# One table-lookup group fewer, one gathered group more, in a recommendation tower on eight cores

## The chip, the cores and the metric

The kernel runs on the 8 cores of one Trainium2 chip. Each core takes 256 of the 2048 rows of the batch and nothing is exchanged between cores. The metric is the device time in microseconds (us) of the slowest core.

## The reference

```
e  = stack([tbl_f[ids[:, f]] for f in 40 fields], axis=1)       # 2048 x 40 x 32, f32
z  = einsum('bke,kef,bkf->bk', e[:, I], W, e[:, J])             # 780 pairs i < j, W is 780 x 32 x 32
h  = concatenate([z, dense_ctx], axis=1)                        # 780 + 16 columns
h  = relu(h @ W_top1 + b_top1)                                  # 512
h  = relu(h @ W_top2 + b_top2)                                  # 256
y  = h @ W_top3                                                 # 1
```

Of the 40 tables, 14 have 1000 rows and 6 have 1250. The other 20 have 12,500 or 125,000 rows. Everything is f32.

## The kernel before, in words

**Groups.** The 40 fields are put in 10 groups of four, so a group's embeddings for 256 rows fill one 128x256 tile, `emb[:, n, :]`. `KIND = "HHHGHGGHGG"` says how each group is fetched. An H group is looked up: its small tables lie in SBUF (`table`) in chunks of 128 rows, VectorE (one `tensor_scalar`, L838) or ScalarE (two `activation`s, L781 and L785) makes a 128x1024 one-hot matrix for a chunk, and TensorE multiplies table chunk by one-hot (`look_up`, L629, 8 matmul instructions a chunk) into PSUM. The five H groups have 8, 8, 8, 10 and 10 chunks. A ring of 8 one-hot buffers is freed by `hot_used`, which every look-up raises by one. A G group is gathered: GpSimd issues 8 indirect DMAs of 32 batch rows times 4 fields (L593, 16 KB each), and VectorE turns the result with one 128x256 transpose (L863). Gathers are numbered from 0 to 39 here, 8 to a group, in group order.

**Units.** The 780 pairs are put in 50 units of four PSUM tiles each. Per unit TensorE multiplies weights by embeddings (`fill_two`, L642, two units at a time, 16 matmul instructions), VectorE multiplies the result by the other embeddings (`product`, L855, 128x1024), and TensorE sums over the 32 dimensions (`drain_units`, L690, two units at a time, 8 instructions of 512 columns) into the bank `z_ps`. After 16 units ScalarE copies `z_ps` out as two blocks of `z` and clears it. Units 48 and 49 make up the last, seventh block, and are drained by L699. The first unit that needs group 3 is unit 2; groups 4, 5, 6, 7, 8 and 9 are first needed by units 8, 12, 16, 22, 32 and 40. The weights' ring in PSUM (`t_ps`) holds three units.

**The top.** Layer 1 (`layer1`, L719) adds, for each of 4 quarters of the 512 outputs, the 7 blocks of `z` and, as an eighth piece with 16 rows, the dense features. Quarters 0 and 2 can be worked on between units, quarters 1 and 3 only after the last fill. Layers 2 and 3 (L734, L740) end the kernel.

**Order.** A planner in the kernel file (class `Plan`) works out one order for all engines from its own constants, and the engines then run through that order, held only by semaphores. Each engine issues in order. Of the constants, which are in a unit of their own, `GATHER_EVERY = 4.2`, `GATHER_LANDS = 10` and `START = 15` say when the planner takes a G group to be there: `START + GATHER_EVERY * (8 * (i + 1) - 1) + GATHER_LANDS` for the i-th. `ONE_HOT = 1.95` and `ONE_HOT_ACT = 5.2` decide which engine makes a one-hot. A fill is not put ahead of the time at which its group is due; drains and layer 1 pieces are put there instead. As soon as a G group is due, its transpose comes ahead of VectorE's next one-hot.

**Pace of the gathers.** On GpSimd every gather is followed by a memset of a scratch tile of 480 columns (L597), and some gathers first wait for a number of products (`GATHER_PACE`), the number that the plan has done 8 of its units before the gather's due time.

**Loads.** SyncE issues, in this order: the ids of the gathers; ids, tables of the H groups with the first weights in between; the dense rows, the rest of the weights, `w1` and `w2`.

Of the kernel before, what the change touches and what calls it, by code (L numbers as in the profile page):

```python
# [29 lines left out]
KIND = "HHHGHGGHGG"  # L30
# [58 lines left out]
LAST = UNITS // ROUND * ROUND  # L89
BLOCK_STARTS = [*range(0, UNITS, ROUND)]  # L90
BLOCK_ENDS = [*BLOCK_STARTS[1:], UNITS]
ZBLOCKS = 2 * (LAST // ROUND) + 1
assert UNITS - LAST == 2
# [82 lines left out]
GATHER_EVERY, GATHER_BEHIND, GATHER_LANDS = 4.2, 8, 10  # L176
START = 15

LATER_HALF = 0.9

PAUSE = 480
# [8 lines left out]
ONE_HOT, ONE_HOT_ACT, PRODUCT, COPY, COPY2 = 1.95, 5.2, 2.75, 1.1, 1.6  # L190


def load_order():

    loads = [("first", 0, 4 * P * FIRST)]
    pieces = [("weights", p, 4 * P * (PIECE_ENDS[p] - (PIECE_ENDS[p - 1] if p else 0))) for p in range(PIECES)]
    for g in range(HOT_GROUPS):
        if g >= FIRST_GROUPS:
            loads.append(pieces.pop(0))
        loads.append(("hot_ids", g, IDS_BYTES))  # L200
        loads.append(("table", g, TABLE_BYTES * CHUNKS[g]))
# [23 lines left out]
class Plan:  # L225


    def __init__(self):
# [18 lines left out]
        self.layer1 = {m: ["dense", *range(ZBLOCKS)] for m in QUARTERS}  # L247
# [116 lines left out]
    def take(self, start, step):  # L364
# [103 lines left out]

GATHER_PACE = []
# [6 lines left out]
def tower(nc, ids, hot_ids, consts, hot_tables, dense_w, tables, weights, w1, w2, out):  # L476
    with ExitStack() as ctx:
# [20 lines left out]
        dense_sb = sb("dense_sb", [DENSE, ROWS + H1])  # L498
        dense, w1_dense = dense_sb[:, 0:ROWS], dense_sb[:, ROWS:]
# [84 lines left out]
        def _(pool):  # L584
# [3 lines left out]
            for i in range(COLD_GROUPS):  # L588
                for t in range(GATHERS):
                    j = GATHERS * i + t  # L590
                    if GATHER_PACE[j] and GATHER_PACE[j] != GATHER_PACE[j - 1]:
                        pool.wait_ge(p_ready, GATHER_PACE[j])
# [4 lines left out]
                    done = nc.gpsimd.memset(pause[:, :], 0.0)  # L597
                    if j:
                        done._wait_ge(paused, j)
                    done.then_inc(paused, 1)  # L600

        @block.tensor
        def _(pe):
# [80 lines left out]
            def drain_units(u):  # L684
# [10 lines left out]
                else:  # L695
                    pe.wait_ge(p_ready, u + 2)
# [7 lines left out]
            def layer1(k, m, groups_out):  # L704
# [5 lines left out]
                if (k, m) == _layer1[0]:  # L710
                    pe.wait_ge(w1_loaded, 16)
                    pe.wait_ge(dense_loaded, 16)
                if k == "dense":
                    pair = w1_dense[:, P * m:P * (m + 1)], dense
                else:
                    pair = w1_sb[:, k, P * m:P * (m + 1)], z[:, k, :]
                    if (k, m) in FIRST_OF_Z:
                        pe.wait_ge(z_out, FIRST_OF_Z.index((k, m)) + 1)
                done = nc.tensor.matmul(h1_ps[m], *pair, start=((k, m) == FIRST_LATE),  # L719
# [258 lines left out]
```

## Time and profile before

| what | value |
|---|---|
| time, median of 3 runs | 120.48 us (119.96 to 120.58) |
| the profiled execution's own time | 120.63 us |
| its span, first to last instruction, slowest core (core 2) | 119.1 us |
| spans of the 8 cores | 117.3 to 119.1 us |
| granted TensorE clock, every core | 1.0 of full speed |
| busy, core 2: TensorE matmul | 106.9 us (90%) |
| VectorE | 85.9 us (72%) |
| GpSimd | 62.8 us (53%) |
| ScalarE | 47.5 us (40%) |
| DMA | 13.37 MB |

The profile is of one execution; its own time is 1.5 us more than its span. A matmul counts as busy while it waits inside the pipeline, so TensorE's share is an upper bound of its work. VectorE's rows show gaps plainly, with what ended each of them.

### The profile page before, as it was taken

The numbers are of one execution on the slowest core, as the hardware profiler recorded it, in microseconds if no ns is written. First come the engines' busy times: TensorE is split into PE (matmuls) and PEld (weight loads), VectorE is DVE, ScalarE is ACT, GpSimd is POOL, SyncE is SP. The second block draws the span as 40 slices with busy tenths as digits, with TensorE's granted clock in tenths as the row PEclk, the third lists the DMA queues.
The fourth block names the chain that finished last, engine by engine and source line by source line (L and its number), as shares of the span: only waits on it lengthen the run. The fifth ranks groups of instructions, "written<-read, shape, count | busy, mean of one in ns | idle before, by whom it ended". The sixth has DMA issues, their size and how long they took to land.

```text
span 119.1 us, 2497 instructions; the slowest of 8 cores (117.3 to 119.1 us)
## 1 busy us (share of the span) xinstructions
PE 106.9 (90%) x1060; PEld 55.2 (46%) x1060; DVE 85.9 (72%) x85; ACT 47.5 (40%) x55; POOL 62.8 (53%) x85
## 2 busy tenths in 40 slices
PE   4938876768999878999999999999999999999993
PEld 3825221225463234554543554543344453588870
DVE  0079999977999579897798989888998987000200
ACT  4077533959999499993820000003000001200212
POOL 0698998988578985878888688730000000000000
DMA  1799999999999982100000000000000000000000
GB/s 47 195 326 338 355 268 233 308 320 395 284 286 325 285 297 98 21 11 6 11 11 11 8 9 17 11 6 0 6 0 0 0 0 6 0 0 0 0 0 0
DMA packets 3917, 13.37 MB, mean 112 GB/s; under 512 B 1073, under 2 KB 1842, under 8 KB 3522
## 3 DMA queue, kind: packets, MB, share of 16 engines
q1 hardware_dynamic: 2624, 12.55, 32.9%
q0 software_dynamic: 1280, 0.66, 3.7%
q8 instruction: 8, 0.13, 0.4%
q14 instruction: 3, 0.02, 0.1%
q10 hardware_dynamic: 2, 0.00, 0.0%
HBM read 13.21 MB, written 0.00 MB: 111 GB/s over the span
## 4 chain that ended last, share of the span: by engine, by line
PE 72%; DMA 14%; issue 5%; DVE 5%; ACT 1%; POOL 1%; SPq 1%; POOLq 0%
PE t_ps L642 23%; PE z_ps L690 16%; PE t_ps L629 11%; DMA gathered<-tbl,rows 8%; PE turn_bank L719 7%; PE t_ps L719 6%; DMA table<-hot_tables 6%; PE turn_bank L629 3%; DVE prod L855 3%; PE t_ps L734 3%; DVE one_hots L838 1%; PE t_ps L740 1%; PE z_ps L699 1%; POOL gathered L593 1%; POOL pause L597 0%
## 5 line engine op out<-in xcount | busy, mean ns | idle before, releaser
L855 DVE TENSOR_TENSOR prod<-t_ps,emb 128x1024 f32<-128x1024 f32 x50 | 58.1, 1216 | 6.4 <-PE t_ps L642 6.1
L593 POOL DMA_INDIRECT gathered<-tbl,rows x40 | 41.4, 1034 | 13.1 <-issue 6.7
L642 PE MATMUL t_ps<-emb,w_sb 32*128 32x256 f32 (+1 forms) x400 | 35.7, 400 | 2.5 <-ACT emb L766 1.6
L642 PEld LDWEIGHTS t_ps<-emb,w_sb 32*128 32x128 f32 (+1 forms) x400 | 23.4, 184 | 17.7 <-issue 11.4
L838 DVE TENSOR_SCALAR one_hots<-hot_idx,first 128x1024 f32<-128x1024 int32 x27 | 25.3, 1001 | 5.3 <-DMA hot_idx<-hot_ids 5.3
L690 PE MATMUL z_ps<-prod,consts_sb 128*32 128x512 f32 x192 | 24.8, 600 | 0.0
L597 POOL MEMSET pause<- 128x480 f32 x40 | 21.0, 525 | 0.0
L781 ACT ACTIVATE one_hots<-hot_idx,first 128x1024 f32<-128x1024 int32 x17 | 19.4, 1139 | 3.7 <-DMA hot_idx<-hot_ids 3.7
L785 ACT ACTIVATE one_hots<-one_hots,first 128x1024 f32<-128x1024 f32 x17 | 19.5, 1150 | 0.6
L791 ACT COPY z<-z_ps 128x512 f32<-128x512 f32 (+1 forms) x4 | 2.1, 532 | 42.4 <-PE z_ps L690 40.3
L629 PE MATMUL t_ps<-one_hots,table 128*32 128x256 f32 x192 | 13.3, 386 | 5.6 <-issue 3.6
L629 PE MATMUL turn_bank<-one_hots,table 128*32 128x256 f32 x160 | 12.1, 387 | 0.4 <-issue 0.3
L629 PEld LDWEIGHTS t_ps<-one_hots,table 128*32 128x32 f32 x192 | 5.0, 109 | 13.7 <-issue 8.4
L870 DVE TENSOR_SCALAR h<-t_ps,consts_sb 128x256 f32<-128x256 f32 x2 | 0.9, 480 | 11.9 <-PE t_ps L719 11.9
L719 PE MATMUL turn_bank<-z,w_sb 128*128 128x256 f32 x28 | 8.5, 409 | 0.0
L690 PEld LDWEIGHTS z_ps<-prod,consts_sb 128*32 128x32 f32 x192 | 4.7, 108 | 7.8 <-issue 4.9
L719 PEld LDWEIGHTS turn_bank<-z,w_sb 128*128 128x128 f32 x28 | 4.7, 189 | 6.6 <-issue 6.3
L629 PEld LDWEIGHTS turn_bank<-one_hots,table 128*32 128x32 f32 x160 | 3.9, 108 | 8.1 <-issue 6.4
L719 PE MATMUL t_ps<-z,w_sb 128*128 128x256 f32 x28 | 6.9, 386 | 0.0
L719 PEld LDWEIGHTS t_ps<-z,w_sb 128*128 128x128 f32 x28 | 5.2, 190 | 1.4 <-issue 0.7
L608 PE MATMUL z_ps<-blank 128*128 128x256 f32 x8 | 3.1, 528 | 1.6 <-DVE blank L874 1.6
L863 DVE STREAM_TRANSPOSE emb<-gathered 128x256 f32<-128x256 f32 x5 | 2.2, 437 | 2.7 <-DMA gathered<-tbl,rows 2.7
(28 smaller groups left out, 29.1 us busy)
## 6 DMA issues: line engine op xcount, KB each, us to landing
hot_idx<-hot_ids SPq DMA_DIRECT2D x5, 512.0 KB, 5.2
w_sb<-w SPq DMA_DIRECT2D x1, 1792.0 KB
w_sb<-weights SPq DMA_DIRECT2D x1, 1664.0 KB
table<-hot_tables SPq DMA_DIRECT2D x3, 512.0 KB, 6.9
w_sb<-weights SPq DMA_DIRECT2D x1, 1536.0 KB
table<-hot_tables SPq DMA_DIRECT2D x2, 640.0 KB
w_sb<-weights SPq DMA_DIRECT2D x1, 896.0 KB
gathered<-tbl,rows POOLq DMA_INDIRECT x40
```

The costliest lines, as they stand in the source:

```text
L593: nc.gpsimd.indirect_dma_start(gathered[:, i, t, :], None, tables[i], bass.IndirectOffsetOnAxis(ap=rows[:, j:j + 1], axis=0),).then_inc(ga ...
L597: done = nc.gpsimd.memset(pause[:, :], 0.0)
L608: nc.tensor.matmul(half, blank[:, 0:P], blank[:, :], start=True, stop=True)
L629: last = nc.tensor.matmul(into[DIM * q:DIM * (q + 1), :], table[:, col:col + DIM], one_hots[:, k % HOT_RING, q, :], start=(n < FIRST_GROUP ...
L642: return nc.tensor.matmul(t_ps[:, s % T_RING, j, :], w_sb[rows, col:col + P], emb[rows, f // PER, :], start=True, stop=True)
L690: last = nc.tensor.matmul(z_ps[DIM * c:DIM * (c + 1), :, :], sel[:, r, :], prod[:, (u + c // 2) % PROD_RING, 2 * (c % 2):2 * (c % 2) + 2, ...
L719: done = nc.tensor.matmul(h1_ps[m], *pair, start=((k, m) == FIRST_LATE), stop=((k, m) == LAST_OF_QUARTER[m]), skip_group_check=True)
L734: last = nc.tensor.matmul(t_ps[:, s2 % T_RING, 2 * m, :], w2_sb[:, k, P * m:P * (m + 1)], h1[:, k, :], start=(k == 0), stop=(k == M1 - 1))
L781: done = nc.scalar.activation(here, hot_idx[:, g, :], ACT.Abs, bias=row_number[:, c:c + 1], scale=-1.0)
L785: done = nc.scalar.activation(here, here, ACT.Relu, bias=one, scale=-1.0)
L838: done = nc.vector.tensor_scalar(one_hots[:, k % HOT_RING, :, :].rearrange("p q b -> p (q b)"), hot_idx[:, g, :], row_number[:, c:c + 1], ...
L855: done = nc.vector.tensor_tensor(result, first, second.broadcast_to([P, 2, 2, ROWS]), ALU.mult)
```

## The change

- `KIND` becomes `"HHHGGHGGGG"`: four H groups (8, 8, 8 and 10 chunks) and six G groups, so 48 gathers. Group 4 is now gathered and group 5 looked up; group 7 is gathered too.
- The planner's gathers are due 3.5 instead of 4.2 units apart, and the pause is 400 instead of 480 columns.
- Gathers 1 to 9 wait for look-ups (0, 3, 6, 8, 11, 14, 16, 19 and 22 of them) and gathers 0 to 8 have no pause behind them; the pauses start behind gather 9 (`PACED_BY_LOOK_UPS - 1`).
- The planner counts a one-hot of VectorE at 1.75 units in the first three groups and 2.2 later.
- The 16 dense features no longer are a piece of layer 1 of their own (4 matmuls, 8 instructions). One matmul with a 16x32 placing matrix puts them into rows 8 to 23 of the last `z` block, ahead of the drain of units 48 and 49, and the 16 rows of `W_top1` go into the last block of `w1`.

```diff
-KIND = "HHHGHGGHGG"
+KIND = "HHHGGHGGGG"
...
+DENSE_AT = PER * (UNITS - LAST)
...
-GATHER_EVERY, GATHER_BEHIND, GATHER_LANDS = 4.2, 8, 10
+GATHER_EVERY, GATHER_BEHIND, GATHER_LANDS = 3.5, 8, 10
...
-PAUSE = 480
+PAUSE = 400
+PACED_BY_LOOK_UPS, LOOK_UPS_EACH, LOOK_UPS_LESS = 10, 2.7, 2
...
-ONE_HOT, ONE_HOT_ACT, PRODUCT, COPY, COPY2 = 1.95, 5.2, 2.75, 1.1, 1.6
+ONE_HOT, ONE_HOT_LATER, ONE_HOT_ACT, PRODUCT, COPY, COPY2 = 1.75, 2.2, 5.2, 2.75, 1.1, 1.6
...
-        self.layer1 = {m: ["dense", *range(ZBLOCKS)] for m in QUARTERS}
+        self.layer1 = {m: list(range(ZBLOCKS)) for m in QUARTERS}
...
+                    if 0 < j < PACED_BY_LOOK_UPS:
+                        pool.wait_ge(hot_used, int(LOOK_UPS_EACH * j) - LOOK_UPS_LESS)
                     if GATHER_PACE[j] and GATHER_PACE[j] != GATHER_PACE[j - 1]:
                         pool.wait_ge(p_ready, GATHER_PACE[j])
...
-                    done = nc.gpsimd.memset(pause[:, :], 0.0)
-                    if j:
-                        done._wait_ge(paused, j)
-                    done.then_inc(paused, 1)
+                    if j >= PACED_BY_LOOK_UPS - 1:
+                        done = nc.gpsimd.memset(pause[:, :], 0.0)
+                        if j >= PACED_BY_LOOK_UPS:
+                            done._wait_ge(paused, j + 1 - PACED_BY_LOOK_UPS)
+                        done.then_inc(paused, 1)
...
                 else:
+                    pe.wait_ge(dense_loaded, 16)
+                    nc.tensor.matmul(z_ps[0:DIM, 0, :], dense_place, dense, start=False, stop=False, skip_group_check=True)
                     pe.wait_ge(p_ready, u + 2)
...
-                    pe.wait_ge(dense_loaded, 16)
-                if k == "dense":
-                    pair = w1_dense[:, P * m:P * (m + 1)], dense
...
+    w1[DENSE_AT:DENSE_AT + DENSE, ZBLOCKS - 1] = a["W_top1"][-DENSE:]
+    place = np.eye(DENSE, DIM, DENSE_AT, dtype=np.float32)
```

## Rows read from the trace of the kernel before

**Rows 1.** Busy time by stretch, core 2: from:to, length, each engine busy (instructions).

```profile
57.35:100.60 43.25, 43.25 (x416) 20.22 (x408) 39.96 (x36) 3.56 (x6) 17.68 (x25) 1.00 0.04 6
100.60:119.10 18.50, 16.34 (x86) 11.91 (x82) 0.88 (x2) 3.65 (x8) 0.00 (x0) 1.00 0.00 0
```

**Rows 2.** VectorE in order of time, core 2: start, us, line [idle before, releaser].

```profile
6.75 18.68 DVE L838 TENSOR_SCALAR one_hots<-hot_idx,first 128x1024 f32<-128x1024 int32 x20 [5.29 <-DMA hot_idx<-hot_ids]
26.07 0.45 DVE L863 STREAM_TRANSPOSE emb<-gathered 128x256 f32<-128x256 f32 x1 [0.65 <-DMA gathered<-tbl,rows]
...
27.86 2.36 DVE L855 TENSOR_TENSOR prod<-t_ps,emb 128x1024 f32<-128x1024 f32 x2 [0.71 <-PE t_ps L642]
...
37.45 2.99 DVE L838 TENSOR_SCALAR one_hots<-hot_idx,first 128x1024 f32<-128x1024 int32 x3
42.50 0.45 DVE L863 STREAM_TRANSPOSE emb<-gathered 128x256 f32<-128x256 f32 x1 [2.07 <-DMA gathered<-tbl,rows]
...
44.52 4.60 DVE L855 TENSOR_TENSOR prod<-t_ps,emb 128x1024 f32<-128x1024 f32 x4
49.49 4.81 DVE L855 TENSOR_TENSOR prod<-t_ps,emb 128x1024 f32<-128x1024 f32 x4 [0.37 <-PE t_ps L642]
54.22 1.20 DVE L838 TENSOR_SCALAR one_hots<-hot_idx,first 128x1024 f32<-128x1024 int32 x1
...
57.35 6.88 DVE L855 TENSOR_TENSOR prod<-t_ps,emb 128x1024 f32<-128x1024 f32 x6 [1.59 <-PE t_ps L642]
64.76 4.62 DVE L855 TENSOR_TENSOR prod<-t_ps,emb 128x1024 f32<-128x1024 f32 x4 [0.53 <-PE t_ps L642]
...
88.11 2.36 DVE L855 TENSOR_TENSOR prod<-t_ps,emb 128x1024 f32<-128x1024 f32 x2 [0.20 <-PE t_ps L642]
...
95.96 4.62 DVE L855 TENSOR_TENSOR prod<-t_ps,emb 128x1024 f32<-128x1024 f32 x4 [0.53 <-PE t_ps L642]
```

**Rows 3.** The same view of core 5: its stall at the second transpose.

```profile
41.14 0.45 DVE L863 STREAM_TRANSPOSE emb<-gathered 128x256 f32<-128x256 f32 x1 [0.60 <-DMA gathered<-tbl,rows]
```

**Rows 4.** GpSimd in order of time, core 2: gathers 3, 7, 9, 15, 39, one pause.

```profile
9.35 1.20 POOL L593 DMA_INDIRECT gathered<-tbl,rows  x1 [0.17 <-issue]
10.55 0.51 POOL L597 MEMSET pause<- 128x480 f32 x1
...
16.86 1.20 POOL L593 DMA_INDIRECT gathered<-tbl,rows  x1 [0.17 <-issue]
...
20.62 1.20 POOL L593 DMA_INDIRECT gathered<-tbl,rows  x1 [0.17 <-issue]
...
32.61 0.95 POOL L593 DMA_INDIRECT gathered<-tbl,rows  x1 [0.17 <-issue]
...
77.09 0.95 POOL L593 DMA_INDIRECT gathered<-tbl,rows  x1 [0.16 <-issue]
```

**Rows 5.** One-hots of VectorE one by one: min/median/max ns, first and last start.

```profile
L838 DVE TENSOR_SCALAR one_hots<-hot_idx,first x1: 734/734/734, 9.7 to 9.7; 128x1024 f32<-128x1024 int32 x1
...
L838 DVE TENSOR_SCALAR one_hots<-hot_idx,first x1: 1301/1301/1301, 10.3 to 10.3; 128x1024 f32<-128x1024 int32 x1
```

**Rows 6.** TensorE in order of time, core 2: first fill, then the end.

```profile
26.69 1.15 PE L642 MATMUL t_ps<-emb,w_sb 32*128 32x256 f32 x16 [0.80 <-ACT emb L766]
...
100.63 0.70 PE L719 MATMUL turn_bank<-z,w_sb 128*128 128x256 f32 x2
101.26 1.13 PE L719 MATMUL t_ps<-dense_sb 16*128 16x256 f32 x4
102.32 0.70 PE L719 MATMUL t_ps<-z,w_sb 128*128 128x256 f32 x2
```

**Rows 7.** DMA traffic from 77 to 81 us, GB/s in 40 slices of 0.1 us.

```profile
GB/s 0 92 51 10 0 10 0 0 0 0 0 0 0 0 0 0 0 72 82 11 0 0 0 0 0 0 0 0 0 0 0 0 0 0 0 0 0 0 0 0
```

**Rows 8.** Groups of the profile's page: busy, mean ns | idle before.

```profile
L785 ACT ACTIVATE one_hots<-one_hots,first 128x1024 f32<-128x1024 f32 x17 | 19.5, 1150 | 0.6
...
L629 PE MATMUL turn_bank<-one_hots,table 128*32 128x256 f32 x160 | 12.1, 387 | 0.4 <-issue 0.3
```

More of the change, by code:

```diff
@@ L92 @@
 ZBLOCKS = 2 * (LAST // ROUND) + 1
-assert UNITS - LAST == 2
+assert UNITS - LAST == 2 and DENSE_AT + DENSE <= DIM
 def z_place(u, j):
@@ L174 @@
 FIRST_LOAD, BYTES_EACH = 9.3, 115e3
-GATHER_EVERY, GATHER_BEHIND, GATHER_LANDS = 4.2, 8, 10
+GATHER_EVERY, GATHER_BEHIND, GATHER_LANDS = 3.5, 8, 10
 START = 15
+DENSE_IN = 0.5
 LATER_HALF = 0.9
-PAUSE = 480
+PAUSE = 400
+PACED_BY_LOOK_UPS, LOOK_UPS_EACH, LOOK_UPS_LESS = 10, 2.7, 2
 TRANSPOSE = 1.0
@@ L205, in load_order @@
     pieces = pieces[-2:]
-    loads += [("dense", 0, 4 * DENSE * (ROWS + H1)),
+    loads += [("dense", 0, 4 * DENSE * (ROWS + DIM)),
               pieces[0], ("w1", 0, 4 * P * ZBLOCKS * H1),
@@ L263, in next_one_hot @@
             ready = max(ready, self.looked_up[k])
-        return min((max(self.dve, ready) + ONE_HOT, "dve"), (max(self.act, ready) + ONE_HOT_ACT, "act"))
+        length = ONE_HOT if len(self.one_hots) < CHUNK_AT[FIRST_GROUPS] else ONE_HOT_LATER
+        return min((max(self.dve, ready) + length, "dve"), (max(self.act, ready) + ONE_HOT_ACT, "act"))
     def cold_at(self):
@@ L338, in piece_ready @@
     def piece_ready(self, k, m):
-        if k == "dense":
-            ready = max(LANDS["w1", 0], LANDS["dense", 0])
-        else:
-            ready = max(self.z_at.get(k, math.inf), LANDS["w1", 0])
+        ready = max(self.z_at.get(k, math.inf), LANDS["w1", 0])
         if m in LATE:
@@ L397, in take @@
             u = self.undrained.pop(0)[0]
-            self.pe = start + DRAIN
+            self.pe = start + DRAIN + (DENSE_IN if u >= LAST else 0.0)
             self.order.append(("drain_units", u))
@@ L465 @@
 FIRST_OF_PIECE = [u for u in range(UNITS) if PIECE_OF[u] not in [PIECE_OF[v] for v in range(u)]]
+assert int(LOOK_UPS_EACH * (PACED_BY_LOOK_UPS - 1)) - LOOK_UPS_LESS <= CHUNK_AT[FIRST_GROUPS]
 GATHER_PACE = []
@@ L497, in tower @@
         z = sb("z", [P, ZBLOCKS, ROWS])
-        dense_sb = sb("dense_sb", [DENSE, ROWS + H1])
-        dense, w1_dense = dense_sb[:, 0:ROWS], dense_sb[:, ROWS:]
+        dense_sb = sb("dense_sb", [DENSE, ROWS + DIM])
+        dense, dense_place = dense_sb[:, 0:ROWS], dense_sb[:, ROWS:]
         w1_sb = sb("w1_sb", [P, ZBLOCKS, H1])
@@ L711, in layer1 @@
                     pe.wait_ge(w1_loaded, 16)
-                    pe.wait_ge(dense_loaded, 16)
-                if k == "dense":
-                    pair = w1_dense[:, P * m:P * (m + 1)], dense
[L715 to L719, printed above, removed]
+                if (k, m) in FIRST_OF_Z:
+                    pe.wait_ge(z_out, FIRST_OF_Z.index((k, m)) + 1)
+                done = nc.tensor.matmul(h1_ps[m], w1_sb[:, k, P * m:P * (m + 1)], z[:, k, :], start=((k, m) == FIRST_LATE),
                                         stop=((k, m) == LAST_OF_QUARTER[m]), skip_group_check=True)
@@ L969 @@
     dense_t = a["dense_ctx"].reshape(CORES, ROWS, DENSE).transpose(0, 2, 1)
-    dense_w = [np.concatenate([dense_t[c], a["W_top1"][-DENSE:]], axis=1) for c in range(CORES)]
+    w1[DENSE_AT:DENSE_AT + DENSE, ZBLOCKS - 1] = a["W_top1"][-DENSE:]
+    place = np.eye(DENSE, DIM, DENSE_AT, dtype=np.float32)
+    dense_w = [np.concatenate([dense_t[c], place], axis=1) for c in range(CORES)]
     maps = [{**shared, "ids": np.ascontiguousarray(ids[c]), "hot_ids": np.ascontiguousarray(hot_ids[c]),
```

## The prediction, as put on record

> **What bounds the kernel now.** I read the busy table by stretch first, then VectorE in order of time, because TensorE's rows look busy even while it waits, then GpSimd in order of time, and last TensorE's rows at the two ends. From 57.35 to 100.60 us VectorE is busy 39.96 of 43.25 us [rows 1]: 34 products and two transposes, with gaps of 0.2 to 0.6 us where it waits for a fill. So from unit 16 on the time is the count of products, 2.31 us a pair (a row of four takes 4.62), plus small gaps. From 100.60 on VectorE is done and TensorE works 16.34 of 18.50 us: a tail of pure TensorE work [rows 1]. The first half is different. VectorE makes 20 one-hots from 6.75 us without a gap (18.68 us), waits 0.65 us for the first gathered group (transpose at 26.07) and starts products at 27.86. After eight products and three one-hots it waits 2.07 us for the second gathered group (transpose at 42.50), and product 8 starts at 44.52, behind two more one-hots [rows 2]. Core 5 waits 0.60 instead of 2.07 us at that place [rows 3], its span is 1.7 us shorter: the landing of gathers there is what sets cores apart. Ahead of unit 16 there is a gap of 1.59 us [rows 2], although its gathers were there: the planner had put the pair's fill behind older drains, since it took the group to come later. I call this a boundary gap.
>
> **Part 1, one-hots and pauses in the first stage.** One-hots alternate between 734 ns and 1301 ns, and the long ones are those that meet a pause: one runs from 10.3 us, the pause from 10.55 to 11.06 [rows 4, 5]. The mean is 18.68/20 = 0.93 us. With no pause, bounds are 0.65 (a short one, its overlap with the next taken off: starts at 9.7 and 10.3) and 0.93; the gathers still get in between, so I take 0.70 to 0.75. Some 19 one-hots of VectorE then end at 6.75 + 13.8 = 20.5 us, 4 us earlier, and the first fill (now 26.69 [rows 6]) could start at 22.5. This gain is not on the path. The transpose of the first gathered group is due in the plan before the first product, VectorE is in order, and the transpose waits for gather 7. That one waits for 16 look-ups: half of the stage plus a little, 17 us, where it was issued at 16.86 before, and landed 9.2 us later [rows 2, 4]. So the transpose goes from 26.07 to about 26.2, and the first product from 27.86 to some 27.2, as its fill is done by then and the one-hot ahead of it may stay. Worth -0.7 us; ends 0 and -4 (if the landing were quick).
>
> One rule of the Trainium skill speaks against this part. While VectorE runs a one-hot of 734 ns, a gather takes 1.20 instead of 0.95 us [rows 4]: it is held, by 0.25 us. The page "SBUF — State Buffer", section "Who interferes with whom", says that VectorE in a two-port mode and GpSimd hold a shared port pair for the full instruction, so a gather's descriptors can wait for a whole one-hot. By that rule, with the one-hots back to back, a gather would lose up to 0.7 us and the forecast would be 0.5 us higher; by the row it stays where it is. The 1301 ns one-hots agree with the lock.
>
> **Part 2, group 4 gathered instead of looked up.** Unit 8 now needs gathers 8 to 15, and no longer ten one-hots. Gather 9 waits for look-up 22, about 20.5 us (before: issued at 20.62 [rows 4]). From then a cycle is 0.95 (gather) + 0.43 (the pause, 0.51 x 400/480) + 0.17 (issue) = 1.55 us, since VectorE makes no one-hots there. Gather 15 goes out at 20.5 + 6 x 1.55 = 29.8 instead of 32.61, and lands 9.2 to 9.9 us later as gathers 7 and 15 did [rows 2, 4] (loads are still running), at 39.4. Transpose 0.45, fill to first product 1.17 (26.69 to 27.86 [rows 2, 6]), a semaphore 0.1: product 8 at 41.1 instead of 44.52. VectorE has nothing else then (the three one-hots at 37.45 are fewer or done earlier). Ends: landing after 6.5 us, product at 37.9, the eight products before it just over; or landing after 12 us, 43.8.
>
> **Part 3, the looked-up group is needed by unit 12.** It needs ten one-hots. ScalarE makes one in 2 x 1.15 = 2.3 us [rows 8] and can start at 22: eight by 40.4. The plan's 5.2 units for ScalarE against 2.2 for VectorE put the last one on VectorE behind product 11. So: product 8 at 41.1, four products 4.6, one-hot 1.0, look-up 0.6, copy 0.4, fill 1.2 gives 48.9; without that gate 46.1. I take 48.4, against 49.49: the lead shrinks to 1.1 us.
>
> **Part 4, units 12 to 49.** Before, unit 12 to unit 16 took 7.86 us (49.49 to 57.35), with a one-hot of 1.20 and the boundary gap of 1.59 [rows 2]. The fifth H group is gone, so the one-hot goes, and the plan has group 6 due 16 units earlier (105.5 for 121.6), before it is needed: 5.1 us, unit 16 at 53.5. Units 16 to 22 took 7.41 us; group 7 is now gathered: a transpose of 0.4, and as the plan takes it at 133.5, later than it gets there, I expect the boundary gap of 1.5 here. Unit 22 at 62.8 (before 64.76). Units 22 to 40 took 23.35 us (64.76 to 88.11); one look-up and two dense instructions less on TensorE, which VectorE's gaps give back in part, -0.3; the plan's last group is due at 189.5, about where it wants it, so half a boundary gap, +0.8. Unit 40 at 86.65. From there as before, 12.47 us (88.11 to 100.58): the last product ends at 99.1, -1.5 us. The removed ten chunks cost TensorE 80 instructions of 12.1/160 = 0.076 us, 6.1 us [rows 8], but nearly all of it lay in time in which VectorE was the bound, so it is counted only as far as said.
>
> Do the gathers keep up? Gathers 9 to 47 are 38 cycles at 1.55 to 1.63 us, I take 1.6: gather 47 at 81.3. Gather 39 was issued at 77.09 and its bytes moved from 78.7 to 78.9 [rows 4, 7], so 2 us: landed at 83.3, transposed by 83.8, product 40 possible at 85.0. It is wanted at 86.65: hidden, by 1.6 us.
>
> **Part 5, the dense rows and the tail.** In the tail four dense instructions took 1.06 us (101.26 to 102.32 [rows 6]); they go. Two instructions of 32 output columns come in ahead of the last drain, not seen before; bounds 0.15 (they overlap like 32-wide ones, 0.076 each) and 0.53 (as two dense ones). I take 0.45. They wait for a load long landed. One layer 1 piece (quarter 2, at 100.63, 0.63 us) may move into a boundary gap: half of it. Tail: -1.06 + 0.45 - 0.3 = -0.9, rounded up to -1.0 with the shorter queue.
>
> **Sum.** -1.5 (products) - 1.0 (tail) = -2.5 us on the profiled 120.63: 118.1; the median is 0.15 lower: **118.0 us**.
>
> **Rivals.**
> (A) The forecast, 118.0 us (116.8 to 119.3): chance 0.5.
> (B) No gaps: group 4 lands after 6.5 us or no gate at unit 12, no boundary gaps. Then the units would reach 40 at about 82, and the last gathers set the end: landing at 81.2 to 83.3 gives product 40 at 82.9 to 85.0, last product 95.4 to 97.5, tail 17.5, 1.55 outside the span: 114.5 to 116.6, say 115.8. For it: VectorE's rows allow it. Against it: an order written for later gathers. Chance 0.22.
> (C) Slower: the gathers are now the bound. Time is the landing of gather 47 plus 0.45 + 0.1 + 1.17 + 12.47 + 17.5 + 1.55 = 33.2 us. It passes 120.5 when the landing is later than 87.3, that is when a cycle averages over 1.70 us. For it: before, gathers 9 to 39 took 56.5 us, 1.88 each [rows 4], with waits for products in between, and such waits remain. At 1.75 us a cycle: 87.0 + 2 + 33.2 = 122.2. Chance 0.13.
> (D) Nothing to tell: gathers 8 to 15, sent closer together into busy DMA engines, land when they did, at about 42.5; product 8 at 43.9 and all later steps shifted by 2.8: 120.8, or 120.2 if the gate at unit 12 hides a part. Chance 0.15.
>
> **Range and chances.** Leaving out the low half of B and C's slow part gives 115.4 to 120.7. A run of this kernel can tell 0.5%, 0.6 us. Faster: A, B and a part of D, 0.77. Same: most of D, 0.12. Slower: 0.11 (C for the greater part).
>
> **What would show each step.** One-hots of VectorE before 21 us near 0.75 us on average, and a VectorE gap of about 5 us ending in "DMA gathered" at 26 (part 1). Product 8 near 41 us, its gap ended by the gathers (part 2). A gap of 2 us ahead of product 12, ended by a fill (part 3). A gap of 1.5 us ahead of product 22 with the gathers already landed, 39 us or so of products from unit 16 (part 4). Gather 47 near 81 us. The tail from the last product 17.5 us instead of 18.5 (part 5). The prediction is wrong if the first transpose comes well before 26 us, since then the 4 us of part 1 count, or if gather 47 is later than 85.

## The result and the profile after

The kernel after takes 128.03 us (median of 4 runs, 127.12 to 137.49), the kernel before beside it 120.53 us. The ratio is 1.060 (95% interval 1.052 to 1.068): 6% slower, outside my range. The profiled execution took 127.51 us. Throughout, a median takes in all runs of a kernel and a ratio only the fast ones, in which neither die is over 1% longer than the other at a lower granted clock and the time is within 1.5% of the fastest; where too few were fast no ratio is given. The cores are no longer alike: before, they had lain between 117.3 and 119.1 us.

```profile
core 0: 117.5 us, clock 0.971
...
core 3: 125.4 us, clock 0.973
core 4: 125.9 us, clock 0.932
...
core 7: 119.3 us, clock 0.957
```

Core 0 is the core nearest to the forecast, so it shows what the change does where little goes wrong. VectorE in order of time, core 0 of the kernel after (L841 one-hots, L866 transposes, L858 products, as L838, L863, L855 in [rows 2]):

```profile
6.56 13.65 DVE L841 TENSOR_SCALAR one_hots<-hot_idx,first 128x1024 f32<-128x1024 int32 x20 [5.10 <-DMA hot_idx<-hot_ids]
28.20 0.45 DVE L866 STREAM_TRANSPOSE emb<-gathered 128x256 f32<-128x256 f32 x1 [7.99 <-DMA gathered<-tbl,rows]
...
29.47 2.33 DVE L858 TENSOR_TENSOR prod<-t_ps,emb 128x1024 f32<-128x1024 f32 x2
32.93 4.62 DVE L858 TENSOR_TENSOR prod<-t_ps,emb 128x1024 f32<-128x1024 f32 x4 [1.13 <-PE t_ps L648]
...
40.15 0.43 DVE L866 STREAM_TRANSPOSE emb<-gathered 128x256 f32<-128x256 f32 x1
41.91 2.36 DVE L858 TENSOR_TENSOR prod<-t_ps,emb 128x1024 f32<-128x1024 f32 x2 [1.32 <-PE t_ps L648]
...
50.10 2.36 DVE L858 TENSOR_TENSOR prod<-t_ps,emb 128x1024 f32<-128x1024 f32 x2 [2.66 <-PE t_ps L648]
...
64.80 11.53 DVE L858 TENSOR_TENSOR prod<-t_ps,emb 128x1024 f32<-128x1024 f32 x10 [2.46 <-issue]
...
89.29 11.53 DVE L858 TENSOR_TENSOR prod<-t_ps,emb 128x1024 f32<-128x1024 f32 x10 [1.32 <-PE t_ps L648]
```

The 20 one-hots take 13.65 instead of 18.68 us, 0.68 each. But what they save becomes a wait of 7.99 us for the first gathered group, whose transpose comes at 28.20 instead of 26.07. From there the sequence is sound: first product 29.47, last product done at 100.82, 71.4 us later (before 27.86 to 100.58, 72.7 us [rows 2]).

Core 4 shows where the time went. VectorE, then GpSimd (L598 gathers, L603 pauses) of core 4 in the same kernel:

```profile
9.31 13.34 DVE L841 TENSOR_SCALAR one_hots<-hot_idx,first 128x1024 f32<-128x1024 int32 x20 [7.84 <-DMA hot_idx<-hot_ids]
36.98 0.45 DVE L866 STREAM_TRANSPOSE emb<-gathered 128x256 f32<-128x256 f32 x1 [14.32 <-DMA gathered<-tbl,rows]
```

```profile
5.97 0.94 POOL L598 DMA_INDIRECT gathered<-tbl,rows  x1 [0.30 <-issue]
14.23 9.23 POOL L598 DMA_INDIRECT gathered<-tbl,rows  x1 [7.33 <-PE t_ps L635]
23.77 0.94 POOL L598 DMA_INDIRECT gathered<-tbl,rows  x1 [0.31 <-PE t_ps L635]
...
28.77 0.94 POOL L598 DMA_INDIRECT gathered<-tbl,rows  x1 [0.30 <-issue]
30.02 0.94 POOL L598 DMA_INDIRECT gathered<-tbl,rows  x1 [0.30 <-issue]
```

Gather 2 waits 7.33 us for the third look-up and then takes 9.23 us instead of 0.94. VectorE makes one-hots back to back until 22.65; the gather ends at 23.46. All later gathers queue behind it, at 1.25 us each, so gather 7 goes out at 28.77 (before 16.86 [rows 4]) and the transpose is at 36.98, 8.2 us later. In the other cores gather 7 goes out between 19.35 (core 0) and 23.19 (core 6). TensorE has nothing to do meanwhile, which costs once more. Core 4 by stretch, columns as in [rows 1], and TensorE (L635 look-up, L648 fill):

```profile
27.70:37.00 9.30, 0.00 (x0) 0.00 (x0) 0.02 (x1) 9.16 (x9) 7.89 (x11) 0.50 0.98 325
37.00:41.30 4.30, 3.05 (x24) 1.52 (x24) 3.32 (x4) 4.24 (x4) 3.80 (x6) 0.50 0.68 217
41.30:50.00 8.70, 8.42 (x97) 4.49 (x96) 7.33 (x7) 1.29 (x2) 7.87 (x12) 1.00 0.07 14
```

```profile
38.11 1.08 PE L635 MATMUL turn_bank<-one_hots,table 128*32 128x256 f32 x8 [11.76 <-DVE one_hots L841]
39.34 2.09 PE L648 MATMUL t_ps<-emb,w_sb 32*128 32x256 f32 x16
```

The granted clock is 0.50 (1.2 GHz) while TensorE idles and until 41.30 us, and a fill takes 2.09 us instead of 1.15 [rows 6]. Before, the clock was 1.0 in every core.

The tail, TensorE at the end of core 0:

```profile
100.21 1.99 PE L722 MATMUL t_ps<-z,w_sb 128*128 128x256 f32 x8
102.13 0.61 PE L703 MATMUL z_ps<-dense_sb 16*32 16x256 f32 x2
102.67 1.07 PE L707 MATMUL z_ps<-prod,consts_sb 128*32 128x256 f32 x16
```

From the last product to the end it is 16.7 us (100.82 to 117.5), before 18.5 [rows 1].

Core 3 ends late for another reason, which I took up only in the experiments: its first transpose is at 29.45, 1.25 us behind that of core 0, but its last product ends at 108.68, 7.9 us behind. VectorE of core 3, kernel after (`remote` is a release that the profile cannot put down to an instruction):

```profile
64.37 4.62 DVE L858 TENSOR_TENSOR prod<-t_ps,emb 128x1024 f32<-128x1024 f32 x4 [3.00 <-remote]
```

### The profile page after: what moved, and what is told of

Read it like the earlier page. It is cut to its first block, busy times and chain, and to the rows that moved or that the text cites. A ratio compares the mean times of both kernels' runs of the same rounds, so it can differ in the third digit from the quotient of the medians.

```text
span 125.9 us, 2323 instructions; the slowest of 8 cores (117.5 to 125.9 us)
## 1 busy us (share of the span) xinstructions
PE 102.4 (81%) x974; PEld 56.2 (45%) x974; DVE 75.7 (60%) x81; ACT 35.8 (28%) x43; POOL 72.3 (57%) x92
## 4 chain that ended last, share of the span: by engine, by line
PE 55%; DVE 19%; DMA 13%; ACT 4%; POOL 3%; issue 3%; SPq 1%; POOLq 0%
PE t_ps L648 19%; DVE prod L858 18%; PE z_ps L696 12%; DMA table<-hot_tables 7%; DMA gathered<-tbl,rows 6%; PE t_ps L635 6%; PE t_ps L722 5%; PE turn_bank L722 5%; POOL gathered L598 3%; PE turn_bank L635 3%; PE t_ps L737 2%; ACT one_hots L784 2%; ACT one_hots L788 2%; DVE emb L866 1%; PE t_ps L743 1%
## 5 line engine op out<-in xcount | busy, mean ns | idle before, releaser
L858 DVE TENSOR_TENSOR prod<-t_ps,emb 128x1024 f32<-128x1024 f32 x50 | 57.9, 1217 | 11.1 <-PE t_ps L648 11.1
L598 POOL DMA_INDIRECT gathered<-tbl,rows x48 | 54.5, 1134 | 16.9 <-issue 7.9
L648 PE MATMUL t_ps<-emb,w_sb 32*128 32x256 f32 (+1 forms) x400 | 36.1, 410 | 4.3 <-DVE prod L858 1.8
L648 PEld LDWEIGHTS t_ps<-emb,w_sb 32*128 32x128 f32 (+1 forms) x400 | 24.2, 189 | 23.9 <-issue 13.9
L841 DVE TENSOR_SCALAR one_hots<-hot_idx,first 128x1024 f32<-128x1024 int32 x22 | 14.8, 745 | 7.8 <-DMA hot_idx<-hot_ids 7.8
L603 POOL MEMSET pause<- 128x400 f32 x39 | 17.5, 448 | 0.0
L635 PE MATMUL turn_bank<-one_hots,table 128*32 128x256 f32 x80 | 6.4, 412 | 11.8 <-DVE one_hots L841 11.8
L635 PE MATMUL t_ps<-one_hots,table 128*32 128x256 f32 x192 | 12.6, 421 | 3.7 <-DMA table<-hot_tables 2.6
L784 ACT ACTIVATE one_hots<-hot_idx,first 128x1024 f32<-128x1024 int32 x12 | 13.7, 1139 | 6.3 <-DMA hot_idx<-hot_ids 6.3
L788 ACT ACTIVATE one_hots<-one_hots,first 128x1024 f32<-128x1024 f32 x12 | 13.8, 1149 | 0.4
L866 DVE STREAM_TRANSPOSE emb<-gathered 128x256 f32<-128x256 f32 x6 | 2.6, 437 | 14.3 <-DMA gathered<-tbl,rows 14.3
L635 PEld LDWEIGHTS t_ps<-one_hots,table 128*32 128x32 f32 x192 | 6.7, 120 | 9.5 <-DVE one_hots L841 3.4
L635 PEld LDWEIGHTS turn_bank<-one_hots,table 128*32 128x32 f32 x80 | 1.9, 112 | 15.5 <-DVE one_hots L841 12.6
L722 PE MATMUL turn_bank<-z,w_sb 128*128 128x256 f32 x28 | 7.4, 394 | 0.0
L614 PE MATMUL z_ps<-blank 128*128 128x256 f32 x8 | 4.0, 651 | 1.6 <-DVE blank L877 1.6
(26 smaller groups left out, 26.2 us busy)
## 6 DMA issues: line engine op xcount, KB each, us to landing
w_sb<-w SPq DMA_DIRECT2D x1, 1792.0 KB, 24.7
```

Of the source, the lines that this page charges most:

```text
L598: nc.gpsimd.indirect_dma_start(gathered[:, i, t, :], None, tables[i], bass.IndirectOffsetOnAxis(ap=rows[:, j:j + 1], axis=0),).then_inc(ga ...
L614: nc.tensor.matmul(half, blank[:, 0:P], blank[:, :], start=True, stop=True)
L635: last = nc.tensor.matmul(into[DIM * q:DIM * (q + 1), :], table[:, col:col + DIM], one_hots[:, k % HOT_RING, q, :], start=(n < FIRST_GROUP ...
L648: return nc.tensor.matmul(t_ps[:, s % T_RING, j, :], w_sb[rows, col:col + P], emb[rows, f // PER, :], start=True, stop=True)
L722: done = nc.tensor.matmul(h1_ps[m], w1_sb[:, k, P * m:P * (m + 1)], z[:, k, :], start=((k, m) == FIRST_LATE), stop=((k, m) == LAST_OF_QUAR ...
L784: done = nc.scalar.activation(here, hot_idx[:, g, :], ACT.Abs, bias=row_number[:, c:c + 1], scale=-1.0)
```

## Experiments

Each time is a median of at least four runs with its lowest and highest; "before" is the kernel before on the same chip. The runs were made on five chips. "The dense part" is: no `dense` piece in layer 1, the dense rows placed in the last `z` block. "Pace" is `GATHER_EVERY`, from which the planner works out both its order and the release of each gather, and "pause" is the number of columns of the memset behind a gather. A core is "held" when products or look-ups in it wait for TensorE although TensorE's inputs are there.

**1. Parting the change.** *pauses_back* is the kernel after without the waits for look-ups and with its pause of 400 columns behind every gather:

```diff
-                    if 0 < j < PACED_BY_LOOK_UPS:
-                        pool.wait_ge(hot_used, int(LOOK_UPS_EACH * j) - LOOK_UPS_LESS)
...
-                    if j >= PACED_BY_LOOK_UPS - 1:
-                        done = nc.gpsimd.memset(pause[:, :], 0.0)
+                    done = nc.gpsimd.memset(pause[:, :], 0.0)
...
```

> The changed kernel with the pace of the first nine gathers undone: a pause of 400 columns behind every gather, no waits for look-ups. New order of groups and dense rows stay. Theory 1 (VectorE's back-to-back one-hots and the waits for look-ups delay gathers 2 to 7, and with them the first transpose, by 2 to 11 us a core): the longest gather in every core is under 1.5 us, gather 7 is issued by 17 us, the first transpose starts at 25 to 27.5 us in all eight cores, one-hots take 0.93 us each again, and the time falls from 128.0 to 119.5 to 121.5 us. Theory 2 (the order with six gathered groups is what costs: more boundary gaps, the group at unit 12 late): the first transpose comes early, but the time stays over 124 us. Theory 3 (a slowed core 3, which stalls for reasons of its own): its span stays above 123 us while the others fall to 118.

126.85 us (123.54 to 130.55), before 120.89: ratio 1.030 (1.018 to 1.042). Gather 7 goes out at 16.5 to 17.2 in every core and the first transpose comes at 25.7 to 26.7. Six cores have spans of 115.2 to 116.7 us. So the delay at the first transpose came from the waits or from the missing pauses; experiment 2 parts them. But core 1 has 122 to 129 us and core 3 about 120, with stalls of up to 3 us between products: a second cause.

*pace_alone* is the kernel before with the waits, and without a pause behind the first nine gathers:

```diff
+                    if 0 < j < PACED_BY_LOOK_UPS:
+                        pool.wait_ge(hot_used, int(LOOK_UPS_EACH * j) - LOOK_UPS_LESS)
...
+                    if j >= PACED_BY_LOOK_UPS - 1:
+                        done = nc.gpsimd.memset(pause[:, :], 0.0)
...
```

> The kernel before with the new pace of the first gathers alone: look-up waits for gathers 1 to 9, no pause behind gathers 0 to 8; five looked-up groups, pause 480 after that. Theory 1 (the pace is the cost): gather 7 is issued at 19 us or later, in some cores 28; first transpose at 28 to 37 us, and the time is 124 to 128 us. Theory 2 (the order of groups is the cost): first transpose 2 us later at most, the later units catch it up since the second gathered group lands when it did, time 119.5 to 121.5 us.

124.73 us (123.61 to 129.53), before 120.89. Gather 7 goes out at 19.5 to 21.3, the first product comes at 29.1 to 30.6, the last product ends at 101.2 to 103.8. The waits with the missing pauses, on the old groups, cost 3 to 4 us.

*dense_alone* is the kernel before with the dense part:

```diff
-        self.layer1 = {m: ["dense", *range(ZBLOCKS)] for m in QUARTERS}
+        self.layer1 = {m: list(range(ZBLOCKS)) for m in QUARTERS}
```

> The kernel before with the dense rows alone moved into the last z block. Forecast by the prediction's part 5: the tail from the last product to the end falls from 18.5 to about 17.6 us and two dense instructions leave the middle, time 119.3 to 119.9 us. By the tail of the changed kernel (16.7 us): 118.5 to 119.0. If the dense matmul ahead of the last drain holds TensorE up, no change, 120.5.

119.59 us (119.0 to 131.23), before 120.89: ratio 0.990 (0.983 to 0.996). It was repeated as *dense_again* on another chip:

> The dense part alone once more, on this chip: 0.98 to 0.995 of before, no core more than 2 us over the others. It is the control for the two runs that each change one number of it.

119.63 us (119.08 to 121.48, 10 runs), before 121.46: ratio 0.989 (0.984 to 0.993). The dense part is good for 1.3 to 1.8 us by the medians, about 1% by the ratios, and beats both kernels.

**2. Waits or missing pauses?** *short_pause* keeps the waits of the kernel after and puts a pause of 16 columns behind gathers 0 to 8.

```diff
+SHORT = 16
...
+                    size = PAUSE if j >= PACED_BY_LOOK_UPS - 1 else SHORT
+                    done = nc.gpsimd.memset(pause[:, 0:size], 0.0)
...
```

> The changed kernel with a pause of 16 columns behind gathers 0 to 8, look-up waits kept. If a memset of any length breaks VectorE's hold and lets the following gather in (theory 1a), no gather is longer than 1.5 us, one-hots average 0.75 us, and the slowest core is at 121 to 123 us of span. If the hold is that of the gather itself, which arrives while one-hots run back to back (theory 1b), the short memset changes nothing: some core still has a gather of several us and the time stays at 126 to 129 us.

130.24 us (128.75 to 132.16), before 120.89. No gather takes over 1.5 us in its profile, yet gather 7 goes out at 19.6 to 23.0 and the first product comes at 29.6 to 32.5. So the gather of 9.23 us is a rarer mishap; gather 7 is late without it. The last product of core 1 ends at 110.46, again late in the middle.

*waits_alone* is the dense part and the waits, with all pauses of 480 columns kept; *no_waits* is the kernel after without the waits and, as there, without the first nine pauses.

```diff
 # waits_alone, on the dense part alone
+                    if 0 < j < PACED_BY_LOOK_UPS:
+                        pool.wait_ge(hot_used, int(LOOK_UPS_EACH * j) - LOOK_UPS_LESS)
 # no_waits, on the kernel after
-                    if 0 < j < PACED_BY_LOOK_UPS:
-                        pool.wait_ge(hot_used, int(LOOK_UPS_EACH * j) - LOOK_UPS_LESS)
```

> The kernel before with the dense rows moved, and gathers 1 to 9 waiting for look-ups as in the change, but every gather still followed by its pause of 480. Against the dense change alone (119.6 us). Theory W (the waits are the cost: look-up 16 comes at 18 to 19 us, since look-ups wait for ScalarE's one-hots, and gather 7 with it): first transpose at 27.5 to 30 us, time 122 to 124.5. Theory P (the missing pauses are the cost, as gathers are held up between back-to-back one-hots): with pauses the first transpose stays at 25 to 27.5 us, time 119.3 to 120.3.

> The changed kernel without the waits for look-ups; gathers 0 to 8 still have no pause behind them, so they go out one behind the other from 4.2 us. Theory W: gather 7 is issued by 15 us in every core, the first transpose comes at 22 to 26 us, and cores other than 1 and 3 span 112 to 116 us. Theory P: gathers 2 to 7 still stick between one-hots, one core or more has a gather of over 3 us, first transpose at 27 us or later. In both, if cores 1 and 3 are slowed by the order with six gathered groups, they span 119 us or more.

*waits_alone*: 125.69 us (125.07 to 126.21), before 121.75, ratio 1.035 (1.024 to 1.045), all cores within 121.0 to 124.1; gather 7 at 20.6 to 24.7. Against the dense part alone (0.989) that is 4.6% for nine waits, with every pause in place. *no_waits*: 135.02 us (130.45 to 137.45), before 121.75, without a ratio. Gather 7 goes out at 13.3 to 14.1; four cores (4 to 7) end at 115.0 to 117.0 us, cores 1 and 3 at 127.1 and 132.8. With neither waits nor pauses cores 0 to 3 start their products at 32 to 37 us, although their gathers are early, and VectorE's one-hots come with gaps of 1.3 to 3.6 us in core 3. What VectorE waits for there is a free one-hot buffer, that is a look-up. TensorE, then VectorE, core 3 of *no_waits* (L633 look-ups, L839 one-hots):

```profile
16.07 1.13 PE L633 MATMUL t_ps<-one_hots,table 128*32 128x256 f32 x4 [0.86 <-issue]
17.58 0.62 PE L633 MATMUL t_ps<-one_hots,table 128*32 128x256 f32 x3 [0.38 <-issue]
19.04 1.13 PE L633 MATMUL t_ps<-one_hots,table 128*32 128x256 f32 x4 [0.84 <-issue]
20.53 0.62 PE L633 MATMUL t_ps<-one_hots,table 128*32 128x256 f32 x3 [0.36 <-issue]
```

```profile
17.61 0.79 DVE L839 TENSOR_SCALAR one_hots<-hot_idx,first 128x1024 f32<-128x1024 int32 x1 [2.24 <-remote]
22.02 0.83 DVE L839 TENSOR_SCALAR one_hots<-hot_idx,first 128x1024 f32<-128x1024 int32 x1 [3.62 <-remote]
```

TensorE starts three or four look-up instructions every 1.5 us, at a granted clock of 1.0 and with the one-hots made, where eight take 0.6 us elsewhere (12.1/160 = 0.076 each [rows 8]). So it is TensorE that is held, and VectorE's one-hots only follow. Cores 0 to 2 show the same steps, most of them 1.4 to 1.5 us apart; core 4 of the same profile shows none. Core 3 is the last one in all six runs.

**3. What holds single cores in the middle.** *near_gathers* is the dense part alone with the old groups, pace 3.5 and pause 400. *lands_early* is *pauses_back* with gathers that the planner takes to land sooner.

```diff
 # near_gathers, on the dense part alone
-GATHER_EVERY, GATHER_BEHIND, GATHER_LANDS = 4.2, 8, 10
+GATHER_EVERY, GATHER_BEHIND, GATHER_LANDS = 3.5, 8, 10
-PAUSE = 480
+PAUSE = 400
 # lands_early, on pauses_back
+GATHER_EVERY, GATHER_BEHIND, GATHER_LANDS = 3.5, 8, 4
```

> The kernel before with the dense rows moved and the gathers nearer (every 3.5 units, pause 400), five looked-up groups still. If gathers sent closer together slow cores 1 and 3 (theory G), their spans are 119 us or more, against 116 to 117 of the others, and the time is over 121. If it is the order with six gathered groups (theory K), all cores are at 115 to 117.5, time 118.5 to 119.8.

> The changed kernel with pauses behind every gather and no look-up waits (as in the run with the pauses back), and the planner's landing time of a gather 4 instead of 10 units: another order, with fills ahead of the drains at the group boundaries. If the boundary gaps (1.3 to 2.7 us each, five of them) come from the plan's late landings, VectorE's idle time between the first and the last product falls by 2 to 4 us and the undisturbed cores go from 115.5 to 112 to 114. If the gathers are the bound then, they stay at 115. If cores 1 and 3 stall whatever the order, they are 4 us or more above the others; if the stalls belong to the gaps of that order, they are not.

*near_gathers*: 129.02 us (128.43 to 130.04), before 121.75, ratio 1.057 (1.046 to 1.067); cores 0 and 4 to 7 are at 116.7 to 118.2, core 2 at 121.8, cores 1 and 3 at 126.2 and 127.7. On another chip *near_gathers_again* gave 129.55 (128.76 to 134.33), before 121.0, with cores 1 and 3 at 124.4 and 127.3; *pauses_back_again* 126.56 (126.18 to 131.06), with cores 1 and 3 at 120.3 and 124.7 and all others at 115.6 to 116.8. The new groups are not needed for it. *lands_early*: 127.59 us (125.06 to 128.88), ratio 1.033 (1.021 to 1.045); another order, and again cores 1 and 3 are last (125.3 and 126.5). My 112 to 114 us for the undisturbed cores missed: the least are at 114.6 and 115.4, and the first products start at 29.5 to 36.1.

> Both at once with pause 400, once more, beside the two runs that part them: 124 to 129 us. If the chip matters for cores 1 and 3 alone, this run shows at once whether they or others are the late ones here.

> The kernel after with its pauses back and no waits for look-ups, once more: 123 to 128 us if one or two cores lose time in the middle of the stage here too, while the best core is near 115. 117.5 to 119.5 us if no core does, which would be the time forecast for the change.

Then one number at a time. *short_pauses* is the dense part with pause 400, *near_pace* with pace 3.5, *order_alone* is *pauses_back* at pace 4.2 and pause 480.

> The dense part alone with the pause behind a gather cut from 480 to 400 columns and nothing else: same groups, same pace by products. Theory P (what slows cores 1 and 3 is that one gather follows the other closer within a burst, 1.57 to 1.8 us instead of 1.66 to 1.9): 124 to 129 us, with cores 1 and 3 over 122 and the rest near 117. Theory R (what slows them is that the gathers run ahead by their pace of 3.5 instead of 4.2, so that more of them fall in the loads' time and next to each other without a wait on products): 119.0 to 120.5, no core over 118.5. In both, gather 7 is issued 0.4 to 0.6 us earlier than before.

> The dense part alone with the pace of the gathers at 3.5 instead of 4.2 in the order written out, pause left at 480. Theory R: 124 to 129 us, cores 1 and 3 over 122. Theory P: 118.5 to 120.5, no core over 118.5.

> The kernel after with the groups in its new order (four looked up, 48 gathers) and the dense part, but spacing as before: pause 480 behind every gather, pace 4.2, no waits for look-ups. If only nearer gathers hurt cores 1 and 3 and the order is harmless, every core is within 2 us of the others; 48 gathers at 1.85 us then end at about 4 + 47 x 1.85 = 91 us if none waited, so the gathers bind the end: last product some 14 us behind the last gather at the latest, about 100 to 103, and 119 to 123 us in all. If the order itself hurts them, cores 1 and 3 are over 124.

*short_pauses* 120.02 us (119.27 to 122.28), before 121.46, ratio 0.989 (0.976 to 1.002): harmless. *near_pace* 124.74 (124.19 to 127.21), ratio 1.028: every core starts its products at 29.8 to 32.1, as the order then has four one-hots ahead of them, and single cores lose more. *order_alone* 126.58 (126.54 to 126.97), ratio 1.048, cores 121.3 to 125.2. My expectation of 119 to 123 missed: the gathers are not what binds, no transpose waits over 1.5 us for them. The order for pace 4.2 has the fills of a new group late. VectorE, core 7 of *order_alone*:

```profile
60.20 4.62 DVE L855 TENSOR_TENSOR prod<-t_ps,emb 128x1024 f32<-128x1024 f32 x4 [4.21 <-PE t_ps L645]
...
71.32 6.94 DVE L855 TENSOR_TENSOR prod<-t_ps,emb 128x1024 f32<-128x1024 f32 x6 [2.90 <-PE t_ps L645]
```

The pace sets two things, the order written out and the release of each gather (`GATHER_PACE`). *near_order* and *near_times* part them.

```diff
 # near_order: order for 3.5; near_times: order for 4.2. Both on the dense part, pause 480
+GATHER_EVERY, GATHER_BEHIND, GATHER_LANDS = 3.5, 8, 10        # near_order alone
...
-    _time = START + GATHER_EVERY * _j - GATHER_BEHIND
+    _time = START + 4.2 * _j - GATHER_BEHIND        # near_order; 3.5 in near_times
```

> The dense part alone with the order written out as for a pace of 3.5, but each gather still released by the products that a pace of 4.2 names, pause 480. Theory O (the order costs: four one-hots stand ahead of the first product, and later groups are turned before their gathers have landed): 123 to 128 us, the first product at 29.5 or later in every core. Theory T (the times of the gathers cost: more of them in flight): 119 to 121 us. Where O holds, near_times stays at 119 to 121.

> The dense part alone with its old order, each gather released by the products that a pace of 3.5 names, pause 480. Theory T: 123 to 128 us, one or two cores over 121 with products that wait 1 to 3 us in the middle of the stage. Theory O: 119 to 120.5, last gather issued some 4 us earlier than with the dense part alone and nothing else changed.

*near_times*: 119.52 us (119.07 to 120.19), before 121.0, ratio 0.987 (0.983 to 0.991): harmless. *near_order*: 133.23 (132.28 to 135.35), ratio 1.098, with all cores at 126.3 to 133.2 us. Its transposes wait for gathers that the order takes to be there, as VectorE of core 0 shows:

```profile
68.32 0.45 DVE L859 STREAM_TRANSPOSE emb<-gathered 128x256 f32<-128x256 f32 x1 [3.23 <-DMA gathered<-tbl,rows]
...
82.77 0.45 DVE L859 STREAM_TRANSPOSE emb<-gathered 128x256 f32<-128x256 f32 x1 [4.15 <-DMA gathered<-tbl,rows]
```

This looked like theory O (the order costs), not theory T (the times of the gathers cost), but it mixed two things: the order of *near_order* wants gathers that its release sends later. So two more runs: *late_order* is *pauses_back* with the order for 4.2 and the release for 3.5, *near_times_short* is *near_times* with pause 400.

```diff
 # near_times_short, on near_times
-PAUSE = 480
+PAUSE = 400
```

> The kernel after without the waits for look-ups, pause 400 behind every gather, gathers released by a pace of 3.5, but its instructions in the order that the planner writes for 4.2. If the order for 3.5 is what costs: no core over 119.5, 117.5 to 121 us; the last gather at 81 to 84 as with the pauses back. If 48 near gathers cost by themselves: one or two cores lose 3 us or more in the middle of the stage again, 123 to 128 us.

> The dense part alone, old order and old groups, early release (3.5) and pause 400 together: gathers as near as in the kernel near_gathers, without its order. If the order costs: 118.5 to 120.5 us. If the nearness costs: 124 to 129 us.

*near_times_short*: 128.62 us (127.43 to 130.67), before 120.75. Old groups, old order, and each of its two numbers had been harmless alone (119.5 and 120.0). Together they let GpSimd run gather and pause without a wait, 1.56 us a cycle, and cores 1 and 3 take 126.8 and 124.3 us while the others take 114.5 to 118.1. Of its gathers after 26 us, 79% follow the one ahead without a wait; in *near_times*, which is as dense (82%) but at 1.63 us a cycle, and in *short_pauses*, which has the 1.56 us but only in half of them, no such loss shows. Theory T, the nearness, holds; theory O falls as the cause of the loss in single cores. One rival is not excluded: the three runs were made on three chips, and *short_pauses* on one on which no kernel had both numbers. So the shorter pause alone might cost on another chip. For the early release that is settled: *near_times* ran on the chip on which *near_gathers_again* had cores 1 and 3 held. *late_order*: 132.43 (130.83 to 135.17); core 1 131.3, and all others 120.5 to 123.6, which is the loss of *order_alone*.

In the stalls themselves a pattern shows. VectorE of core 1, *near_times_short* (L851 products), then GpSimd of the same core (L592 gathers, L596 pauses):

```profile
34.69 2.35 DVE L851 TENSOR_TENSOR prod<-t_ps,emb 128x1024 f32<-128x1024 f32 x2 [2.22 <-remote]
39.34 2.35 DVE L851 TENSOR_TENSOR prod<-t_ps,emb 128x1024 f32<-128x1024 f32 x2 [2.30 <-remote]
...
56.26 4.62 DVE L851 TENSOR_TENSOR prod<-t_ps,emb 128x1024 f32<-128x1024 f32 x4 [3.13 <-remote]
...
71.78 4.62 DVE L851 TENSOR_TENSOR prod<-t_ps,emb 128x1024 f32<-128x1024 f32 x4 [3.08 <-remote]
```

```profile
33.98 0.95 POOL L592 DMA_INDIRECT gathered<-tbl,rows  x1 [0.17 <-issue]
...
38.66 0.95 POOL L592 DMA_INDIRECT gathered<-tbl,rows  x1 [0.17 <-issue]
...
55.71 0.46 POOL L596 MEMSET pause<- 128x400 f32 x1
58.26 0.95 POOL L592 DMA_INDIRECT gathered<-tbl,rows  x1 [2.09 <-DVE prod L851]
...
71.28 0.45 POOL L596 MEMSET pause<- 128x400 f32 x1
73.78 0.95 POOL L592 DMA_INDIRECT gathered<-tbl,rows  x1 [2.06 <-DVE prod L851]
```

Two of the held products start 0.71 and 0.68 us after a gather starts, two 0.09 and 0.05 us after a pause ends (55.71 + 0.46, 71.28 + 0.45). I took every product of the eleven kernels with a pause of 400 columns that starts at least 1.0 us after both the end of VectorE's last instruction and the end of its fill (the eighth matmul instruction of its unit): there are 58, and 57 start either 0.62 to 0.74 us into a gather or within 0.12 us behind a pause's end. The windows were not named ahead of the runs; they make up 0.24 of a cycle's 1.56 us, 15%. In all 58 the last two gathers had started 1.56 us apart, and 53 lie in cores 1 and 3. The nine kernels with a pause of 480 columns have 2 such products. In the trace's record of semaphores TensorE's increment for such a fill comes 0.02 to 0.03 us ahead of the product, 1.0 to 4.1 us behind the end that the profile models for the fill. So TensorE's signal or the fill's true end is what is late, not VectorE. Why it is let go at GpSimd's two points, and why mostly in cores 1 and 3, is open. On the chip of *near_pace* it was core 7 that was last.

## Why the prediction was wrong

**The step that failed: part 1, "That one waits for 16 look-ups: half of the stage plus a little, 17 us".** Gather 7 went out at 19.35 in the best core and 28.77 in the worst. Two terms were too small. The greater one in seven cores is the wait itself: by the ends of TensorE's rows the 16th look-up was over at 18.2 us in core 0 and at 18.8 to 21.9 in the others, not at 17, and from that end to the gather that waits for it 0.8 us pass at the least. The one-hots were faster than forecast, but they start at 6.5 to 9.3 us, when their ids have landed, and look-ups go in the order of chunks, so one of ScalarE's (2.3 us each [rows 8]) holds the faster ones of VectorE. The other one is the queue, which I had not costed: gather 2 waits for look-up 3, over at 10.3 us in core 0 and at 14.5 in core 6, and every gather behind it follows at 1.25 us or at its own wait. That adds 0.3 to 1.2 us for gather 7 in seven cores, and in core 4, behind the gather of 9.23 us, 7.8 us. *pace_alone* and *waits_alone* show 3.8 and 3.9 us over the kernel before for the waits, the second one with all pauses kept and with the dense part's gain in it. I had written that the transpose at about 26.2 would cost nothing against 26.07; it came at 28.2 to 37.0.

**A second step failed, in part 4: "Gathers 9 to 47 are 38 cycles at 1.55 to 1.63 us, I take 1.6".** The size was right (1.56 us), but I took the cycle as free for everyone else. Together with the early release it held TensorE in cores 1 and 3: *pauses_back*, without the first cause, is still 3.0% and, on another chip, 4.5% slower than before.

**The rule set beside it.** I took the price of the row, a hold of 0.25 us, and no 0.7. In the eight cores seven gathers took 1.26 to 1.34 us in that stage, and one took 9.23 us. The Trainium skill, page "SBUF — State Buffer", section "Who interferes with whom", has the loser of the shared port pair wait for a whole instruction; here the gather was held through about thirteen one-hots of 0.67 us, so the rule had the right sign, and its price, like mine, was too small in that core. It is one gather in one profile; that VectorE's one-hots held it is read from their times alone, and *short_pause* shows that gather 7 is late without it.

**TensorE's clock was not in the sum.** Before, TensorE's longest wait was 1.9 us in cores 0, 2 and 5. With one of 4 to 12 us near the first product every core shows a granted clock of about 0.5 for some microseconds, and the second pair of products waits 1.13 us where before it waited 0.18.

**Part 2.** Product 8 at 41.91 in core 0, forecast 41.1. That is near, but by luck. GpSimd, core 0 of the kernel after, gather 15:

```profile
32.54 0.95 POOL L598 DMA_INDIRECT gathered<-tbl,rows  x1 [0.16 <-issue]
```

It goes out at 32.54, forecast 29.8 (before 32.61), since gather 9 went out at 22.90 and not at 20.5. It had landed by the transpose at 40.15, which waits for nothing, so within 7.6 us, where I took 9.2 to 9.9: two errors that cancel. And it is the fill that ends the gap ahead of product 8, not the gathers as I wrote. **Part 3.** Gap of 2.66 us ahead of product 12, ended by a fill, forecast 2; product 12 is at 50.10, forecast 48.4. **Part 4.** Three boundary gaps of 2.46, 1.32 and 1.32 us instead of one of 1.5 and half a one; unit 22 is at 64.80 (forecast 62.8) and unit 40 at 89.29 (86.65), but the last ten products took 11.53 us and not 12.47. From first to last product core 0 took 71.4 us, forecast 71.9 (27.2 to 99.1); the sum is right, its terms only in part. Gather 47 at 82.63 in core 0, forecast 81.3, and hidden. **Part 5.** The tail is 16.7 us, forecast 17.5. The two dense instructions cost 0.54 (102.13 to 102.67; 0.45 forecast) for the 1.06 of the four [rows 6]; a layer 1 piece has left the tail whole, not half, and the next one starts 0.6 us ahead of the last product's end. In *dense_alone* the tail is 17.5 us, and the kernel gains 1.3 us.

Six cores of *pauses_back* end at 115.2 to 116.7 us, some 2.5 us below before: that is the forecast of the sum (118.1 less 1.5 outside the span), for the kernel without the waits and in the cores that are not held.

**The rivals.** None had the cause. C named slower by late gathers, but put it at the last gather, and gather 47 did not bind in core 0; D put it at group 4. The late gather was the first group's, and I had given the first transpose a bound only downwards ("ends 0 and -4"). The second cause, cores held in the middle when gathers follow each other at 1.56 us, no rival named.

## What to carry to other kernels

Where a wait is put on an issue, ask when the waited-for chain gets there, by its latest start and its slowest member and not by its mean, and cost every issue that queues behind the first one. A cover that looks like lost time (a pause between gathers) may be what keeps another engine going: take it away in one place and look at all cores before taking it away everywhere. Two changes that each cost nothing can cost some 7% together (*near_times_short* against *near_times* and *short_pauses*), so undo them in pairs too, and on one chip.

## What the runs showed of the hardware that I had not expected

- A gather's issue took 9.23 us instead of 0.94 while VectorE made one-hots back to back (core 4, kernel after).
- With gather and pause in an unbroken cycle of 1.56 us, TensorE's signals came up to 4.1 us late, mostly in cores 1 and 3 and in 57 of 58 cases at a granted clock of 1.0, and 57 of the 58 waits ended at two fixed points of GpSimd's cycle. With 1.63 us a cycle and more (pause 480) nine kernels show 2 of them.
- TensorE's look-ups can be held too: in core 3 of *no_waits* it started three or four look-up instructions every 1.5 us where eight take 0.6.
- In the kernel after, the idle times of TensorE of 4 to 12 us near the first product came with a granted clock of about 0.5 for some microseconds in all eight cores; a fill then took 2.09 instead of 1.15 us.
